# A limit of four outstanding weight pieces, and an expert's adds and gathers issued one or two pieces sooner

### What is the reference?

```python
x = layernorm(x + linear_attention(x))            # x: 2048 x 1024 on each core
S = swapaxes(softmax(x @ Wg.T))                   # 8 experts
G, I = top_k(S, 512)                              # each expert picks 512 tokens
for e in range(8):
    h = gelu(x[I[e]] @ W1[e] + b1[e])             # 512x1024 @ 1024x4096
    new_x[I[e]] += G[e] * (h @ W2[e] + b2[e])     # 512x4096 @ 4096x1024
out = layernorm(x + new_x)
```

### What does the change do?

Each piece from the fifteenth on is requested only when the piece four places ahead of it has landed, beside the old wait for its slot. The adds of expert e are issued before the request at step 14 of expert e rather than before that at step 0 of expert e+1, so that two requests that stood ahead of them stand behind them. The gathers are issued after step 2 instead of step 3 for all but the first expert.

```diff
+AHEAD = 4
             def wload(gi):
                 e, k = divmod(gi, NPC)
                 if gi >= RING:
+                    gpsimd.wait_ge(s_wld[(gi - AHEAD) % RING], 16 * ((gi - AHEAD) // RING + 1))
                     gpsimd.wait_ge(s_tffn, piece_done(gi - RING))
                 src = w1_d[e, k] if k < 8 else w2_d[e, (k - 8) // 4, (k - 8) % 4]
                 gpsimd.dma_start(out=ring[:, gi % RING, :],
...
             for gi in range(RING, E * NPC):
                 e, k = divmod(gi - RING, NPC)
-                if k == 0 and e > 0:
-                    scatter_adds(e - 1)
+                if k == 14 and e < E - 1:
+                    scatter_adds(e)
                 wload(gi)
-                if k == (3 if e > 0 else 6) and e + 1 < E:
+                if k == (2 if e > 0 else 6) and e + 1 < E:
                     gathers(e + 1)
                 if k == 8 and e + 1 < E:
                     b2load(e + 1)
```

### Where does the old version spend its time?

The page is one execution under the profiler, slowest core; times in us unless marked ns, Lnnn a source line. Parts: engine busy times, 40 slices in busy tenths (PEclk is TensorE's granted clock), DMA queues, the critical chain, the costliest instruction groups (busy, mean ns, idle before and its releaser), DMA issues.

```text
span 1109.9 us, 13134 instructions; the slowest of 8 cores (1090.7 to 1109.9 us)
## 1 busy us (share of the span) xinstructions
PE 981.3 (88%) x4908; PEld 452.9 (41%) x4999; DVE 252.0 (23%) x679; ACT 278.1 (25%) x419; POOL 210.0 (19%) x244
## 2 busy tenths in 40 slices
PE   4873149999999999999999999999979999999991
PEld 2431024444444444444444444444434444444440
DVE  3677735211110021002011201120112001100283
ACT  1343023301330133012311231123101330133074
POOL 0266020200320031103020302030202203020101
PEclk9775559999999999999999999999989999999996
DMA  9989979999999999999999999999999999998595
GB/s 270 330 186 225 290 175 174 172 185 178 170 169 188 174 172 165 184 173 174 164 184 174 171 163 181 177 173 163 178 180 169 161 168 177 172 163 152 178 364 224
DMA packets 39390, 210.55 MB, mean 190 GB/s; under 512 B 4448, under 2 KB 4960, under 8 KB 22304
## 3 DMA queue, kind: packets, MB, share of 16 engines
q0 software_dynamic: 26432, 161.51, 84.7%
q1 hardware_dynamic: 12464, 47.92, 12.8%
q10 hardware_dynamic: 432, 0.27, 0.1%
HBM read 306.17 MB, written 37.75 MB: 310 GB/s over the span
## 4 chain that ended last, share of the span: by engine, by line
PE 66%; DMA 12%; another core or an unknown queue 6%; DVE 6%; issue 4%; SPq 2%; POOL 1%; ACT 1%; DVEq 0%; ACTq 0%; POOLq 0%
PE bank L759 34%; PE bank L782 28%; DMA exg<-x1bf,idx 8%; DMA x1bf<-exT 2%; DMA cf_s<-cf 2%; SPq L376 1%; PE bank L698 1%; DMA exT<-x1acc,idx 1%; DVE half_st L1129 1%; PE bank L510 1%; DVE half_st L1130 1%; POOL exg L412 1%; DVE ring L882 1%; DVE outsb L1144 1%
## 5 line engine op out<-in xcount | busy, mean ns | idle before, releaser
L759 PE MATMUL bank<-exT,ring 128*128 128x512 bf16 x2006 | 445.7, 380 | 4.5 <-ACT exT L1282 1.8
L782 PE MATMUL bank<-ring,big 128*128 128x512 bf16 x1876 | 420.3, 381 | 2.3
L759 PEld LDWEIGHTS bank<-exT,ring 128*128 128x128 bf16 x2048 | 198.4, 98 | 241.8 <-issue 8.0
L782 PEld LDWEIGHTS bank<-ring,big 128*128 128x128 bf16 x1920 | 187.7, 98 | 222.8 <-issue 4.6
L1293 ACT ACTIVATE big<-bank,b1f 128x512 bf16<-128x512 f32 x256 | 175.9, 687 | 314.6 <-PE bank L759 313.5
L404 POOL DMA_DIRECT2D ring<-w x128 | 73.9, 592 | 529.3 <-PE bank L782 347.4
L1282 ACT ACTIVATE exT<-bank 128x1024 bf16<-128x1024 bf16 x32 | 32.6, 1023 | 392.9 <-PE bank L698 392.9
L1123 DVE SCALAR_TENSOR_TENSOR outsb<-bank,G,outsb 128x512 f32<-128x512 f32 x56 | 42.1, 751 | 386.8 <-PE bank L782 386.8
L412 POOL DMA_INDIRECT exg<-x1bf,idx x32 | 34.1, 1066 | 186.2 <-DVE idx L978 144.9
L994 DVE CAST b2bc<-bank 128x512 bf16<-128x512 f32 x16 | 11.1, 692 | 224.4 <-PE bank L706 224.2
L427 POOL DMA_INDIRECT x1acc<-outsb,idx x28 | 52.0, 1857 | 10.5 <-issue 9.6
(11 more groups left out here) (201 smaller groups left out, 382.7 us busy)
## 6 DMA issues: line engine op xcount, KB each, us to landing
ring<-w POOLq DMA_DIRECT2D x128, 1024.0 KB, 42.2
ring<-x1acc SPq DMA_DIRECT2D x16, 512.0 KB, 11.5
out<-ring SPq DMA_DIRECT2D x16, 512.0 KB, 8.1
big<-xT SPq DMA_DIRECT2D x3, 2048.0 KB, 16.2
ring<-x SPq DMA_DIRECT2D x3, 2048.0 KB, 22.6
x1acc<-ring SPq DMA_DIRECT2D x3, 2048.0 KB, 37.9
big<-xT SPq DMA_DIRECT2D x2, 1024.0 KB, 12.6
outsb<-x SPq DMA_DIRECT2D x1, 2048.0 KB, 25.4
```

The source lines that it names most:

```text
L759: mm = tensor.matmul(bank[kk % 2][:], slot[gi % RING][:, kt, 128 * jj:128 * (jj + 1)], exT2[e % 2][:, kt * KSEL:(kt + 1) * KSEL], start=(k ...
L782: mm = tensor.matmul(PS4[sN][:], h1T(8 * q + f)[:, 128 * sN:128 * (sN + 1)], slot[gi % RING][:, f, :], start=(q == 0 and f == 0), stop=(q ...
```

### How fast was the old version?

| | before |
|---|---|
| three runs, us | 1117.56, 1177.98, 1114.46 (median 1117.56) |
| profiled execution, us | 1111.8 |
| its span on the slowest core (core 2), us | 1109.9 |
| spans of the cores 0 to 7, us | 1091.5, 1101.8, 1109.9, 1094.2, 1090.7, 1101.7, 1106.7, 1091.9 |
| TensorE busy (matmul) | 981.3 us, 88% |
| VectorE / ScalarE / GpSimd busy | 252.0 / 278.1 / 210.0 us |
| software DMA queue (GpSimd's) | 161.51 MB written, 84.7% of the span of 16 engines |
| hardware DMA queue of SyncE | 47.92 MB, 12.8% |

### What was predicted before the run?

TensorE was taken to bound the kernel where the change acts, DMA close behind. Terms of 2.1 + 5.7 + 3.0 + 3 x 2 gave 17 us at most, about 12 on the slowest core: from 1117.6 to 1104 us, range 1091 to 1122.

### Did it help?

The edit hardly moved the run time (-0.29%).

| | before | after |
|---|---|---|
| median of 20 runs, us | 1111.2 | 1107.61 |
| ratio to the kernel before, 95% interval | | 0.9971 [0.9957, 0.9985] |
| profiled execution, us | 1111.8 | 1106.75 |
| its span on the slowest core, us | 1109.9 (core 2) | 1105.2 (core 4) |

The change makes the kernel faster by 0.29%, some 3.2 us of 1111. (The three runs of before that were known ahead of the result, with a median of 1117.56 us, all lay above the median of the twenty.) The ratio leaves out the executions that took over 1.5% longer than the fastest one, three before and one after.

What follows compares the result with a forecast made beforehand.

Steps and rivals of the forecast that it cites:

- the 3.0 us: Core 2, last expert: wait where late adds hold up the final gather, counted as 3.0 us of gain.
- the tail moves only with its start: After TensorE: the tail is bound by VectorE's and ScalarE's order, so it shifts only when its start does.
- bound by TensorE: Between 650 and 770 us: TensorE busy 119.35 of 120 us, never waiting for a weight piece.
- 20 to 30 us sooner: Adds, and so indices and gathers, land 20 to 30 us sooner; most of that is off the path.
- two pieces for the limit and two for the order: Limit of four cuts a backlog of about six pieces by about two; two more requests fall behind the adds.
- the sum: Waits on the path on core 2 plus clock recoveries: 2.1 + 5.7 + 3.0 + 3 x 2 = 17 us at most.
- 2.1 + 5.7 us: Core 2's waits on the path: 2.1 us at the second expert and 5.7 us near 822 us.
- two clock recoveries of 2 us: After each wait on the path the clock is low for some 2 us; three such recoveries were counted.
- the way to a slower kernel: Four pieces too few, DMA idles some 5 us per expert, TensorE waits for weights: about 1145 us; slower by over 2% 0.09.

Runs made afterwards that it cites:

- the order alone: Changed kernel without the limit of four outstanding pieces, adds and gathers still issued sooner: 0.9975 [0.9944, 1.0007] of the kernel before.
- the limit alone: Changed kernel with adds and gathers back at their old places, limit of four outstanding pieces kept: 0.9979 [0.9946, 1.0012] of the kernel before.
- the two that moved the gather up: Changed kernel, last expert's gather from input x ahead of the last adds: 0.9932; or from x1acc before the last two weight pieces: 0.9959 of the kernel before.

### Why was the prediction right in the experts and wrong behind them?

**The measured outcome and its cause.** The kernel became 0.29% faster (0.9971 [0.9957, 0.9985]), about 3.2 us, where 12 to 14 us (1104 from 1117.6) had been forecast. The gain in the experts is real: the slower cores begin the last expert's last W1 matmul 7.2 us sooner (1014.9 against 1022.1 us on average). But 4.8 us of it are given back behind that point (87.7 against 82.9 us to the end). The cause is the final gather, which the last group of matmuls and all of the final normalisation need. It is the last transfer of a DMA queue that has as much to move as before, and it lands only 2.3 us sooner (1038.3 against 1040.6 us), so TensorE comes earlier and waits longer. With 2 MB of the last expert's weights left out and nothing else changed (on another chip, where the changed kernel itself was not timed), no last group waited, the tail took 81.7 or 81.8 us on all eight cores and the time was 0.9896 of the kernel before.

**Where the step failed.** The prediction counted the 3.0 us that the last group of matmuls waited for VectorE among the gains, since earlier adds would bring an earlier final gather, and said that the tail moves only with its start. On the slowest core the wait rose to 6.8 us. The adds did land sooner and the gather was issued 16 us sooner, but the weight pieces ahead of it were still moving (DMA share 0.97, against 0.16 before), and it took 22 us to land instead of 12. With the last two pieces held back behind the gather it came in time again (used 12.8 us after its last issue), but then the output stores pinned the tail, at 85.3 us on average, and the time was 0.9959 [0.9939, 0.9979]; what lengthened these stores stays open. The prediction called the experts bound by TensorE, from its 119.35 busy of 120 us, with DMA close behind. At the end it was the DMA queue that set the time: the last weight piece was requested 20 us later than before (1003.7 on one slow core of after, 983.7 on one of before) and landed 1 us sooner (1035.3 and 1036.2).

**The adds.** An expert's adds were forecast to land 20 to 30 us sooner. From an expert's last result to the next indices the slowest core took 43.2 to 60.4 us before (mean 51.9) and 37.4 to 48.9 after (42.0): about 10 us. The estimate cut two pieces for the limit and two for the order, and only the order's count. With the order alone the last W1 matmul of the slower cores came 5.4 us sooner than with neither part, with the limit alone not at all (1028.3 and 1035.1 against 1033.7 us on one chip, one execution each; the kernel with neither part was the one before with its final gather moved up, which acts only behind the seventh expert). Under the limit alone VectorE waited 109.2 us for the adds on the slowest core, against 111.7 with neither part, although the adds' time from issue to landing had fallen from 39.0 to 22.5 us: GpSimd simply issued them up to 21 us later. The Trainium skill, DMA: Bandwidth & Descriptors, section "Two DMAs through the same engine are not ordered", says that within one queue of one engine descriptors start in order. The traces agree as far as they go: moving adds ahead of two pieces brought them forward, and holding pieces back in front of them did not.

**What was right.** The waits for gathered rows were on the path and mostly went: 8.6 us on the slowest core in the experts before (7.8 of them in the sum), 2.8 after, and the dip of TensorE near 822 us is gone. The tail apart, 2.1 + 5.7 us and two clock recoveries of 2 us make 11.8, and 9.4 were found between the two slowest cores, 7.2 in the mean. The 2 us are what the low clock cost, not how long it lasted: right after the 5.7 us wait 31 matmuls took 8.86 us, where 31 took 7.07 in an earlier expert. DMA stayed fed in the experts and TensorE never waited for weights, so the way to a slower kernel did not happen.

**The base.** The forecast started from 1117.56 us, the median of three runs; the median of twenty is 1111.2. The range held the measured time, but the forecast gain over its base was four times the one measured.

### What carries over to other kernels?

In this kernel, whose DMA queue had packets at all times, holding requests back shortened the time from issue to landing (39.0 to 22.5 us) and brought no data sooner; another place in the order did, and it pushed something else back. Follow the last transfer to the end of the kernel before counting an earlier wait as won, and measure from the moment the data was ready to the moment it is used, not from issue to landing. In the changed kernel only the cut of the traffic in front of the last transfer gave an undisturbed tail (81.8 us); the two that moved the gather up left 83.6 to 88.1 us on the slower cores.

### What did the runs show of the hardware?

The cores are not alike within one execution: some end near 1090 us and others near 1105 (after: 1089.4, 1104.5, 1103.0, 1092.0, 1105.2, 1092.3, 1088.4, 1097.8), mostly one of each two neighbours, and which one changes from run to run. The Trainium skill, HBM Reference, section "Specifications (TRN2)", says that the two cores of a domain share its bandwidth; no run here changed what a neighbour does, so whether this is the reason stays open.

The queue did not run dry on all engines at once. Before the final gather landed, the DMA share of core 4 of the changed kernel was 0.58, 0.19 and 0.06 in three stretches of 5 us (about nine, three and one of 16 engines). The Trainium skill, DMA: Bandwidth & Descriptors, section "Latency and other measured facts", says that DMA engines 7 and 15 are usually slower than the others; the share fits a few late engines, but no row here shows an engine by itself.
